# Attention and mixture of experts on one core: later projection slots, routing products on Pool, zero matmuls on TensorE

## The diff under test

Three things at once. VectorE forms the slots of the later projections two steps after their matmul and directly after the step's scores; ScalarE's copies stay one step after it, and seven table entries or waits move with them (the projections of slots 3 and 1 and the second half of k go into later steps, the first two down products from steps 10 and 12 to 12 and 14). The routing becomes five stages in steps 4 to 8: maxima and comparisons stay on VectorE, products and sums of [128, 32] go to Pool, with a semaphore each way. TensorE gets 25 matmuls of a zero tile, 128x128 by 128x512 in f16, into banks that the next matmul overwrites: 14 ahead of the first transposes, 7 after the value projection, 3 and 1 around the last position scores ahead of the loop.

```diff
-    Q_AT, K_AT, P_AT = {6: 3, 14: 1}, {4: 2, 16: 1, 22: 3}, {8: 3}
+    Q_AT, K_AT, P_AT = {7: 3, 16: 1}, {4: 2, 22: 1, 29: 3}, {10: 3}
+    ROUTE_AT = (4, 5, 6, 7, 8)
-    DOWN_AT = (10, 12, 18, 20, 25, 27, 31, 34, 37, 40, 42, 44, 50, 52, 59, 61)
+    DOWN_AT = (12, 14, 18, 20, 25, 27, 31, 34, 37, 40, 42, 44, 50, 52, 59, 61)
+        zeros = sb("zeros", [P, 512], F16)
...
# Pool
+            pool.memset(zeros[:, :], 0.0).then_inc(s["zeros_set"], 1)
...
+            def route(stage):
+                places = order_bc[:, :].unsqueeze(1).broadcast_to([P, T, E])
+                if stage == 4:
+                    ge(pool, "den_inv", 1)
+                    pool.tensor_tensor(cw[:, :, :], rank[:, :, :], mx[:, :].unsqueeze(2).broadcast_to([P, T, E]),
+                                       ALU.mult).then_inc(s["cw_made"], 1)
+                    return
+                if stage == 0:
+                    pool.wait_ge(s["order_in"], 16)
+                ge(pool, "route_pick", stage + 1)
+                at = pick[stage // 2][:, :, :]
+                if stage % 2 == 0:
+                    pool.tensor_tensor(at, at, places, ALU.mult).then_inc(s["route_pool"], 1)
+                elif stage == 1:
+                    pool.tensor_scalar(rest[:, :, :], at, -2.0, 1.0, ALU.mult, ALU.mult).then_inc(s["route_part"], 1)
+                    ge(pool, "route_part", 1)
+                    pool.tensor_tensor(rest[:, :, :], rest[:, :, :], lg[:, :, :], ALU.add).then_inc(s["route_pool"], 1)
+                else:
+                    pool.tensor_tensor(rest[:, :, :], pick[0][:, :, :], at, ALU.add).then_inc(s["route_part"], 1)
+                    ge(pool, "route_part", 2)
+                    pool.tensor_tensor(rank[:, :, :], rest[:, :, :], lg[:, :, :], ALU.mult).then_inc(s["route_pool"], 1)
...
(in Pool's loop, after the step's split_hidden and add_expert, ahead of split_w13 and split_w2)
+                if step in ROUTE_AT:
+                    route(ROUTE_AT.index(step))
...
# TensorE
+            def keep_busy(dst, count):
+                for _ in range(count):
+                    pe.matmul(dst[:, :], zeros[:, 0:P], zeros[:, :], start=True, stop=True)
+
+            pe.wait_ge(s["zeros_set"], 1)
+            keep_busy(ac_ps, 14)
             pe.wait_ge(s["tab_in"], 16)
...
             mm.then_inc(s["v_mm"], 1)
+            keep_busy(ac_ps, 7)
             content_scores(0)
...
             position_scores(1)
+            keep_busy(tp_ps[0], 3)
             position_scores(evac_at[0])
             angles(1, -1)
+            keep_busy(tp_ps[0], 1)
...
# VectorE
-            def route():
...
+            def route(stage):
+                k, first = divmod(stage, 2)
+                spread = mx[:, :].unsqueeze(2).broadcast_to([P, T, E])
+                ge(dve, "lg_exp" if stage == 0 else "route_pool", max(stage, 1))
+                if stage == 4:
+                    V.tensor_reduce(den[:, :], rank[:, :, :], AX.X, ALU.add).then_inc(s["route_max"], 1)
+                    ge(dve, "route_max", 5)
+                    V.tensor_scalar(den[:, :], den[:, :], 2.0, None, ALU.mult).then_inc(s["route_pick"], 1)
+                    ge(dve, "route_pick", 5)
+                    V.reciprocal(mx[:, :], den[:, :]).then_inc(s["den_inv"], 1)
+                    return
+                at, left = pick[k][:, :, :], (rest if k else lg)[:, :, :]
+                src = at if first else left
+                V.tensor_reduce(mx[:, :], src, AX.X, ALU.max).then_inc(s["route_max"], 1)
+                ge(dve, "route_max", stage + 1)
+                if first:
+                    src = order_bc[:, :].unsqueeze(1).broadcast_to([P, T, E])
+                V.tensor_tensor(at, src, spread, ALU.is_equal).then_inc(s["route_pick"], 1)
...
                     add_scores(step)
+                if step - 2 in K_AT:
+                    make_slot(K_AT[step - 2], "k")
+                if step - 2 in Q_AT:
+                    make_slot(Q_AT[step - 2], "qv")
+                    make_slot(Q_AT[step - 2], "qu")
+                if step - 2 in P_AT:
+                    make_slot(P_AT[step - 2], "p")
...
-                if step - 1 in K_AT:
-                    make_slot(K_AT[step - 1], "k")
-                if step - 1 in Q_AT:
-                    make_slot(Q_AT[step - 1], "qv")
-                    make_slot(Q_AT[step - 1], "qu")
-                if step - 1 in P_AT:
-                    make_slot(P_AT[step - 1], "p")
...
-                if step == LOGITS_AT + 2:
-                    routing = route()
-                if routing:
-                    next(routing, None)
-                    next(routing, None)
-                    next(routing, None)
+                if step in ROUTE_AT:
+                    route(ROUTE_AT.index(step))
```

More of the change, by code:

```diff
@@ L182, in build @@
         names = """x_in wpj_in tab_in cols_in rows_in order_in wf_in wpt_in trig_in enc_in consts_set pad_set ones_set
-            placed_set edge_set
+            placed_set edge_set zeros_set
             wp4_made wq4_made wk4_made wpt_held wpt_made bias_sum bias_made wr_hi wr_lo
@@ L186, in build @@
             p_mm q_mm k_mm held_p held_qv held_k held_qu slot_p slot_qv slot_k slot_qu v_mm v_hi v_lo
-            lg_mm lg_copied lg_max lg_off lg_exp route_step cw_made
+            lg_mm lg_copied lg_max lg_off lg_exp route_max route_pick route_part route_pool den_inv cw_made
             bd_mm bd_out ac_mm scored exp_done turned_mm hi_made lo_made pv_mm
@@ L799, in _ @@
                     elif K_AT[step] == 1:
-                        pe.wait_ge(s["slot_qu"], slots_made("qu", 1))
+                        pe.wait_ge(s["y_scaled"], 4)
                     else:
-                        pe.wait_ge(s["y_scaled"], 4)
+                        pe.wait_ge(s["y_scaled"], 6)
                     project_k(K_AT[step])
@@ L818, in _ @@
                         elif what == (1, 0):
+                            pe.wait_ge(s["slot_qu"], slots_made("qu", 1))
+                        elif what == (2, 0):
                             pe.wait_ge(s["slot_k"], slots_made("k", 1))
-                        elif what == (2, 0):
+                        elif what == (3, 0):
                             pe.wait_ge(s["slot_k"], slots_made("k", 3))
@@ L1027, in _ @@
             place_diagonals(0)
-            routing = None
             for step in range(0, LAST + 1):
```

## The program it belongs to

```python
x = L0_attn_x                                   # (8, 512, 128)
xn = _layernorm(x, axis=-1)
x = x + attn(xn, ...) + ffn(xn, W13, W2, Wr)

# attn
xn = normalise(x) * gamma + beta
q = (xn @ Wq + bq).reshape(b, s, H, HD)         # H 16, HD 8
k = (xn @ Wk + bk).reshape(b, s, H, HD)
val = (xn @ Wv + bv).reshape(b, s, H, HD)
p = (pe @ Wpos).reshape(s, H, HD)
AC = einsum('bihd,bjhd->bhij', q + u, k)
BD = _relative_shift(einsum('bihd,jhd->bhij', q + v, p))
attn = softmax((AC + BD) / sqrt(d), axis=-1)
out = einsum('bhij,bjhd->bihd', attn, val).reshape(b, s, d) @ Wf + bf

# ffn
probs = softmax(xf @ Wr, axis=-1)               # 8 experts
top_probs, top_idx = top_k(probs, 2)
cw = (top_probs / top_probs.sum(-1), scattered to the 8 experts)
for e in range(8):
    x1, x3 = split(xf @ W13[e], 2, axis=-1)
    out = out + cw[:, e:e + 1] * ((silu(x1) * x3) @ W2[e])
```

## Where the time went without the edit

| | before |
|---|---|
| time, median of 2 runs | 221.27 us (220.95 to 221.58) |
| the profiled execution | 220.32 us, span of its slowest core (core 3) 218.5 us |
| spans of the eight cores | 212.0 to 218.5 us |
| mean granted TensorE clock of the cores | 0.906 (core 3) to 0.960 |
| busy, core 3 | PE 84%, DVE 72%, ACT 64%, POOL 58% |
| chain that ended last | PE 56%, DVE 17%, issue 10%, ACT 8%, POOL 6% |

### Its profile

How to read it: one execution, slowest core, us unless ns; L and a number is a source line. 1 busy time by engine, 2 the same in 40 slices (tenths; PEclk the granted TensorE clock), 3 DMA queues, 4 the chain that set the end, 5 groups by cost and what they waited for, 6 DMA issues and landing times.

```text
span 218.5 us, 4945 instructions; the slowest of 8 cores (212.0 to 218.5 us)
## 1 busy us (share of the span) xinstructions
PE 184.0 (84%) x1716; PEld 124.4 (57%) x1716; DVE 157.2 (72%) x338; ACT 140.2 (64%) x264; POOL 125.8 (58%) x165
## 2 busy tenths in 40 slices
PE   0686999773969987999898988989979999998864
PEld 0434347451458646677447647656567677766653
DVE  2659667896775954787697695876867978779752
ACT  3763465676453884468757866776777875678852
POOL 8643045632271646079789498596985983365200
PEclk9996559997576995799969999999999999999997
DMA  6954041905096374500545352604500541000001
GB/s 168 264 150 157 0 186 23 354 20 195 6 234 87 157 215 78 192 4 0 187 105 193 100 192 78 214 14 183 192 0 3 197 153 44 0 4 0 3 0 48
DMA packets 8175, 24.03 MB, mean 110 GB/s; under 512 B 1176, under 2 KB 4184, under 8 KB 6104
## 3 DMA queue, kind: packets, MB, share of 16 engines
q1 hardware_dynamic: 7864, 23.45, 34.0%
q10 hardware_dynamic: 288, 0.28, 0.4%
HBM read 15.06 MB, written 8.67 MB: 109 GB/s over the span
## 4 chain that ended last, share of the span: by engine, by line
PE 56%; DVE 17%; issue 10%; ACT 8%; POOL 6%; DMA 2%; DVEq 0%; ACTq 0%; POOLq 0%
PE bank L708 11%; PE bank L676 7%; PE bank L661 7%; PE bank L647 6%; PE bank L720 6%; PE bank L632 4%; PE bank L635 3%; DVE PTl L956 3%; PE bank L689 3%; DVE hb L987 3%; ACT hb L505 2%; DVE bdr L949 2%; PE bank L588 2%; PE bank L592 2%; DMA acc<-x 2%
## 5 line engine op out<-in xcount | busy, mean ns | idle before, releaser
L494 ACT ACTIVATE bdr<-bdr,nmax 128x512 f32<-128x512 f32 x64 | 46.2, 722 | 23.3 <-DVE nmax L949 23.0
L956 DVE TENSOR_TENSOR PTl<-bank,PTh 128x512 f16<-128x512 f32 x64 | 43.5, 682 | 3.6 <-ACT PTh L499 3.5
L676 PE MATMUL bank<-tab,bdr 128*128 128x128 f32 x256 | 40.1, 281 | 3.2 <-DVE PTl L956 2.7
L499 ACT ACTIVATE PTh<-bank 128x512 f16<-128x512 f32 x64 | 37.5, 589 | 8.2 <-PE bank L676 7.9
L708 PE MATMUL bank<-xnT,w 128*128 128x512 f16 (+1 forms) x144 | 38.8, 410 | 1.5 <-DVE placed L883 1.3
L676 PEld LDWEIGHTS bank<-tab,bdr 128*128 128x128 f32 x256 | 29.9, 145 | 15.1 <-issue 10.1
L647 PE MATMUL bank<-slot_k,slot_qu 32*128 32x512 f16 x64 | 26.1, 409 | 12.4 <-DVE nmax L949 10.1
L386 POOL TENSOR_SCALAR hh<-hb 128x512 f16<-128x512 f32 (+1 forms) x24 | 14.8, 618 | 29.8 <-DVE hb L995 29.0
L389 POOL TENSOR_TENSOR hl<-hb,hh 128x512 f16<-128x512 f32 (+1 forms) x24 | 27.8, 1158 | 2.0
L949 DVE CUSTOM_DVE_ANT_0 bdr<-bank,placed 128x512 f32<-128x512 f32 x32 | 22.0, 688 | 8.3 <-PE bank L661 8.1
L987 DVE SCALAR_TENSOR_TENSOR hb<-hb,bank 128x512 f32<-128x512 f32 (+1 forms) x24 | 16.4, 685 | 14.3 <-ACT hb L505 14.3
(11 more groups left out here) (131 smaller groups left out, 337.5 us busy)
## 6 DMA issues: line engine op xcount, KB each, us to landing
scratch<-bdw SPq DMA_DIRECT2D x8, 1026.0 KB, 7.5
bdr<-scratch SPq DMA_DIRECT2D x8, 1024.0 KB, 4.9
wstage<-W SPq DMA_DIRECT2D x8, 344.0 KB
w2stage<-W SPq DMA_DIRECT2D x8, 128.0 KB
trig_sb<-trig SPq DMA_DIRECT2D x1, 640.0 KB, 7.5
enc<-encoded SPq DMA_DIRECT2D x1, 513.0 KB, 9.2
w2stage<-W SPq DMA_DIRECT2D x8, 44.0 KB
tab<-table SPq DMA_DIRECT2D x1, 320.0 KB, 5.1
```

What stands on the lines that cost most here:

```text
L494: act.activation(e, e, ACT.Exp, bias=nmax[:, k % GU:k % GU + 1], scale=-1.0).then_inc(s["exp_done"], 1)
L499: act.activation(PTh[:, k % PTR, :], turned_bank(k)[:, :], ACT.Copy).then_inc(s["hi_made"], 1)
L676: mm = pe.transpose(turned_bank(k)[:, c * P:(c + 1) * P], scores_of(k)[:, c * P:(c + 1) * P], idf)
L956: V.tensor_tensor(PTl[:, k % PTR, :], turned_bank(k)[:, :], PTh[:, k % PTR, :], ALU.subtract).then_inc(s["lo_made"], 1)
```

## Measured

Change in run time: -4.6%.

The changed kernel's time is 0.9538 of the kernel before (95% interval 0.9465 to 0.961), 4.6% less. Seven executions of it stand behind the ratio and took 208.97 to 211.96 us, with a median of 209.7 us. The medians of all timed runs, 211.96 us against 221.13 us, also contain executions that the ratio leaves out, as some of their cores were granted a lower clock or they took over 1.5% longer than the fastest (up to 224.2 us after and 229.55 us before).

What follows compares the result with a forecast made beforehand. No one engine was taken as the bound where the change acts: before 100 us TensorE waits for VectorE, then runs at half clock. Savings of 8.5 us less 2.5 gave 6 us, so 215.3 us, between 211 and 219.5.

Steps and rivals of the forecast that it cites:

- the opening: Ahead of the transposes at 7.57 us: fourteen zero matmuls raise TensorE's clock, 3.9 us shrinking towards 2.2; 1.5 us saved.
- the gap at 16 us: TensorE idle from 16 to 18 us, clock 0.50 until about 31: seven zero matmuls fill it, 3.5 us saved.
- The steps behind: TensorE's 2.95 us wait at 54.23, then half clock: later slots and Pool products save 1.5 us waiting, 2 us clock.
- Against it: Costs: about 1 us for VectorE waiting on Pool and the later first down product, 1.5 us for clock drops elsewhere.
- the strongest way to the other side: Steps 4 to 8: Pool's splits delay routing products, VectorE stalls, TensorE idles and loses its clock; 223 us, no separate chance.
- The price for clock drops that fall elsewhere: On the slowest core, clock drops falling at other places were charged 1.5 us against the savings.
- The front's two terms: Savings from zero matmuls: 1.5 us before the transposes and 3.5 us around TensorE's idle from 16 to 18 us.

## Review

### Why the prediction was right in its direction and too small in its size

The forecast was 215.3 us from 221.3 us, between 211 and 219.5. The ratio of 0.9538 is worth 221.27 x 0.9538 = 211.05 us, at the edge of that range, and of the seven executions behind it, 208.97 to 211.96 us with a median of 209.7 us, six lie below the range. The direction was right, and the gain was 10.2 us by the ratio where 6 were forecast. In the mean of the cores it was 9.25 us: 0.2 in the opening, 2.5 over the gap at 16 us, 6.45 from step 3 to 16 and little elsewhere, against a forecast of 1.5, 3.5 and 3.5 us less 2.5 us of costs.

**The main cause.** Most of the gain is time in which VectorE came late to a step's scores between step 3 and step 16, and TensorE stood still behind it. VectorE stood in its queue behind slots that waited for ScalarE's copies, and behind small routing operations that were slow beside Pool's. TensorE's waits for it, up to the one behind score 16, fell from 9.3 to 5.6 us on core 0. From the score of step 3 to that of step 16 the kernel went from 47.26 to 40.81 us, mean of the cores. With VectorE's slots formed one step later and nothing else changed, that stretch took 40.99 us and the kernel 0.9762 of its time (interval 0.972 to 0.9804). With the routing's products on Pool and nothing else changed it took 42.70 us and the kernel 0.9765 of its time (0.9667 to 0.9863).

**The gap at 16 us and the half clock behind it, 3.5 us: mechanism right, term a microsecond too large.** The forecast let seven matmuls of zeros hold the clock up. The granted clock from 20 to 26 us went from 0.50 to 0.73 on the eight cores before to 1.00 on seven of them and 0.72 on core 6. From the value projection to score 3 the mean went from 17.5 to 15.0 us, 2.5 us. The Trainium skill, "TensorE: Matmul & The Clock Gate", section What's actually happening, has the clock set by how busy TensorE has been recently; this case agrees: a wait of 2.95 us went with half clock at 54 us on core 3 before, a wait of 3.01 us came ahead of the dip near 58 us on core 2 after, and with the gap at 16 us filled seven cores had none behind it.

**The opening, 1.5 us: the step that failed is its start, 7.57 us, read on one core and taken for all.** The forecast had fourteen matmuls of zeros bring the clock up before the transposes. They end between 6.1 and 7.1 us. On the three cores where x lands early the transposes begin 0.99 to 1.40 us later and the first pair of projections takes 1.02 to 1.10 us. On the five others TensorE idles 1.81 to 4.09 us first and the pair takes 1.91 to 2.05 us: nothing is gained. On three of those (cores 0, 2 and 7) the second pair takes 1.91 us too, where the same cores took 1.58, 1.13 and 1.53 us for it before. From first normalisation to value projection the eight cores took 6.98 to 11.16 us, mean 8.56, against 8.72 before; core 2, the slowest, took 11.16 us where it had taken 8.86. With the zeros alone added to the kernel before, the mean was 7.96 us, so the opening is worth 0.2 to 0.8 us in the mean. (The forecast's own numbers, 3.9 us shrinking to 2.2, come to 1.7 us and not 1.5.)

**The steps behind, 3.5 us: the waiting was mis-sized and the clock part did not come.** The forecast gave 1.5 us for waiting and 2 us for clock, and looked at one wait, near 54 us. It measured 6.45 us from step 3 to 16. Of these, 5.4 us lie from score 3 to 7 and from 12 to 16, where all eight cores had a clock of 1.00 before and after, so a higher clock gave none of it. From score 7 to 9 the clock did rise (0.73 to 1.00) and the stretch fell by 1.2 us, which is all that it can have given; from 9 to 12 it stayed low (0.82 and 0.78) and nothing was gained. There were three waits of VectorE for ScalarE's copies, in steps 5, 7 and 15, of 0.85, 1.60 and 1.22 us on core 0; the third, with the two slot instructions behind it and 2.33 us of TensorE's idle, was not in the sum at all, and score 12 to score 16 alone gave 2.2 us (12.95 to 10.73). The routing was priced from one stretched operation; moved alone it took 3.0 us out of steps 3 to 9 and 4.6 us out of steps 3 to 16.

**Against it, 2.5 us: the wait came, its cost did not show.** VectorE does wait for Pool's queue, 2.21 us at once, as the strongest way to the other side had it. But it falls where VectorE waited for ScalarE before, so it cost part of the second gain instead of turning the first. The later down products, together with the other moved entries, cost 2 us from score 9 to 12 (8.45 us with later slots alone, 10.50 us with the entries) and gave 1.4 us from score 7 to 9; the mean span was 208.6 and 208.8 us. The price for clock drops that fall elsewhere was right in kind, though not in the total: core 3 was the slowest before through dips between steps 9 and 24 (12.4 and 40.0 us for scores 9 to 12 and 12 to 24, means 10.5 and 38.1), and core 2 is the slowest after through its opening, with half clock from 12 to 18 us.

**Parts do not add.** Zeros alone took 2.8 us off the mean span, the routing alone 4.6, later slots alone 5.8, the entries alone 5.0; together they took 9.25. Only the zeros add in full (208.1 to 205.1 us when they are put on top), for they act in another stretch. The other three meet on VectorE and in the waits of TensorE for it. Over the executions behind their ratios the mean span was 208.6 to 209.3 us with later slots alone, 208.5 to 208.9 us with the entries too, and 208.1 to 208.9 us with the routing on top, so neither shows a gain on top of the later slots. The front's two terms came out 2.3 us smaller than forecast in all, which hides part of the miss behind them. What each part is worth on the slowest core stays open, as the intervals of these ratios overlap.

### What to carry to other kernels

On an engine that others wait for, look in program order for every instruction whose input another engine makes in the same step, add up the waits ahead of all of them, and move each behind work that is ready; one such move can be worth more than the arithmetic it touches. Gains from moves that shorten the same stretch of the same engine are compared with all of them in place, since one removed wait uncovers the next. Filler matmuls belong to the arrival times of all cores, not to that of the core whose trace is open; whether more of them would pay here, where the early cores would then wait, was not run.

### What the runs showed of the hardware that had not been expected

- A VectorE operation on [128, 32] of 0.19 us took up to 1.30 us beside a Pool operation on two SBUF tiles, and ended within 0.05 us of it, in both cases read.
- The first normalisation started between 6.3 and 9.0 us on the eight cores of one execution of the changed kernel (6.3 to 8.7 us before). The three cores that started by 6.38 us ended at 201.7 to 202.8 us, the five others at 206.2 to 207.8 us.
- The wait ahead of a matmul does not tell by itself whether it is slow. On core 2 the transposes right behind an idle of 4.09 us took 0.63 us, as on core 1 behind 1.40 us; the next four, after 1.41 us more of idle, took 1.12 us, and the pairs of projections behind them 1.92, 1.91 and 1.82 us.
